# A decoder layer on one core: every loop of the five engines written out

## The chip, the core and the metric

The kernel runs on 1 core of a Trainium2 chip. A core has five engines that run their own instruction streams and meet through semaphores: TensorE (PE in the rows; the loading of its weights is listed apart as PEld), VectorE (DVE), ScalarE (ACT), GpSimd (POOL) and SyncE (SP), which here issues all transfers. The metric is the device time of one execution in microseconds, the median of several runs. The profile comes from one execution on the same core.

## The reference

A pre-norm decoder layer on x of 32 sequences x 64 tokens x 512 numbers, in fp32. Three parts add to x in turn:

```
x = x + attn(layernorm(x))            # autocorrelation by FFT, top 4 delays, softmax, mix of shifted rows
x = x + xattn(layernorm(x), ctx, mask, bias, Wq, Wk, Wv, Wo)     # 32 heads of 128, 64 x 64 scores
x = x + ffn(layernorm(x), packed 4-bit weights)                  # 512 -> 1376 -> 512, gate * sigmoid(gate) * up
```

```
q, k, v = x @ Wq, ctx @ Wk, ctx @ Wv
score = q k^T / sqrt(128) + bias;  probs = softmax(score where mask);  out = (probs v) @ Wo
w[k, n] = q[k, n] * s[g, n] - (z[g, n] + 1) * s[g, n],   g = k // 128
```

## The kernel before

Every fp32 operand of a product is split into two fp16 halves, and `split_mm` (line 92) makes each product as three matmuls per step of the contraction: high x high, high x low, low x high. ScalarE makes the high half out of PSUM or of raw weights, VectorE or POOL the low one.

The program has three phases, one behind the other. Each is written by hand: an engine's stream is a list of steps, and semaphores with counted values order the engines.

- **Mixing** (`mixing_phase`). 2048 tokens in eight pieces of 256, two streams in turn. `half_turns` lists ten halves; halves 3 to 6 are a loop of two passes with two halves each (line 229). A half begins on PE with the turn of the context rows, `low<-ident,xsc` (line 312), where it has one.
- **Attention** (`attention_phase`). Outer: 16 pairs of heads i (`NP`). Inner: 4 groups c of 512 tokens (`NCH`), written out. `pairs` (line 710) makes 15 pairs a loop on each of the five engines and writes the last one out. In one group PE projects q of the next group (`wq_split`), turns the probabilities of this one (`pT_ps`, line 838), projects k (`wk_split`), makes the heads (`oT_ps`), projects v (`wv_split`), makes the next scores, and makes the output (`out_ps`, with `wo_split`). At a pair's first group SP loads the raw weights of the pair after it; they are split in the group c = 2 (`wq`, `wk`, `wv`) and at the pair's end (`wo`). The bias of a group is loaded two groups ahead (line 745), and POOL adds the mask to it (line 783).
- **FFN** (`ffn_phase`). 11 tiles of the 1376 inner columns, 128 wide, the last one 96. PE makes gate and up for four groups of 512 tokens, 96 matmuls per tile. The weights of a tile are 24 small transfers by SP (`load_gate_up`, lines 1278 to 1282: packed numbers, scales and zeros, four rows of groups for each of gate and up), then unpacked by VectorE (lines 1231 to 1244), split by ScalarE (line 1486) and POOL (line 1393). SP issues the transfers of the next tile when VectorE has unpacked the last (`f_wf`), since they go to one buffer. `tiles` (line 1339) writes tile 0 out, makes tiles 1 to 8 a loop of four passes with two tiles each, and writes tiles 9 and 10 out. At the end come the down products: two loops on PE of six and two passes (lines 1560 and 1563), with loops on ScalarE, VectorE and SP that scale, add and store the 16 row tiles.

In a loop the address of a transfer's rows and the value that a wait compares with are worked out from the loop's register by instructions of their own (ISA and REGISTER_ALU in the lists below); a number known when the program is built stands in the instruction.

The loop over the pairs, as every engine writes it:

```
            prologue()
            with eng.Fori(0, NP - 1) as i:
                for c in range(NCH):
                    step(i, c, True)
            for c in range(NCH):
                step(NP - 1, c, c < NCH - 1)
```

Of the kernel before, what the change touches and what calls it, by code (L numbers as in the profile page):

```python
# [27 lines left out]
NCH = TOK // CH  # L28
TT = CH // P
# [3 lines left out]
NP = H // HP  # L33
# [81 lines left out]
def mixing_phase(g):  # L115
# [14 lines left out]
    NQ = TOK // (2 * QC)  # L130
    BK = 2
    with ExitStack() as ctx:
# [79 lines left out]
        def first_tile(u, c):  # L212

            return (2 * c + u) * QT
# [8 lines left out]
        def half_turns(eng, half):  # L223


            half(0, None, None, None, (0, 0))
            half(1, (0, 0), None, None, (1, 0))
            half(2, (1, 0), (0, 0), None, (0, 1))
            with eng.Fori(0, NQ - 2) as c:
                half(2 * c + 3, (0, c + 1), (1, c), (0, c), (1, c + 1))  # L230
                half(2 * c + 4, (1, c + 1), (0, c + 1), (1, c), (0, c + 2))
            c = NQ - 1
            half(2 * c + 1, (0, c), (1, c - 1), (0, c - 1), (1, c))
            half(2 * c + 2, (1, c), (0, c), (1, c - 1), None)
            half(2 * c + 3, None, (1, c), (0, c), None)
# [4 lines left out]
        @block.sync  # L240
        def _(sp):
            xv = d["x"].rearrange("b s d -> (b s) d").rearrange("(t p) d -> p t d", p=P)
            cv = d["ctx_4096"].rearrange("b s d -> (b s) d").rearrange("(t p) d -> p t d", p=P)
            sp.dma_start(x1[:, 0:QT, :], xv[:, 0:QT, :]).then_inc(s_x0, 16)
            sp.dma_start(fwd[:, :, :, :], d["fwd"]).then_inc(s_fwd, 16)
            sp.dma_start(x1[:, QT:2 * QT, :], xv[:, QT:2 * QT, :]).then_inc(s_x1, 16)
            sp.dma_start(inv[:, :, :, :], d["inv"]).then_inc(s_inv, 16)
            sp.dma_start(nyq_fix[:, :], d["nyq_fix"]).then_inc(s_inv, 16)
            sp.dma_start(x1[:, 2 * QT:, :], xv[:, 2 * QT:, :]).then_inc(s_x, 16)
            for u, st in enumerate(streams):  # L250
                sp.dma_start(st.raw[:, :, :], cv[:, bass.ds(first_tile(u, 0), QT), :]).then_inc(st.landed, 16)
            with sp.Fori(0, NQ - 1) as c:
                for u, st in enumerate(streams):
                    sp.wait_ge(st.c_lo, c + 1)
                    sp.dma_start(st.raw[:, :, :], cv[:, bass.ds(first_tile(u, c + 1), QT), :]).then_inc(st.landed, 16)

            sp.wait_ge(streams[1].dftw, BK * NQ)
            load_weight(sp, g, 0, 0)
            load_weight(sp, g, 1, 0)
            sp.wait_ge(streams[1].inverse, QT * NQ)  # L260
            load_weight(sp, g, 2, 0)
            load_weight(sp, g, 3, 0)

        @block.gpsimd
        def _(pool):
# [9 lines left out]
            def half(n, front, back, late, first):  # L275
# [19 lines left out]
                if front:  # L295
                    pool.wait_ge(st.c_hi, c + 1)
                    pool.tensor_tensor(st.xsc[:, 1, :, :], st.raw[:, :, :], st.xsc[:, 0, :, :],
                                       ALU.subtract).then_inc(st.c_lo, 1)

            half_turns(pool, half)  # L300

        @block.tensor
# [330 lines left out]
def load_weight(sp, g, w, i):  # L633

    if w < 3:
        src = g.dram["L0_xattn_W" + "qkv"[w]].rearrange("(k p) n -> p k n", p=P)[:, :, bass.ds(i * W, W)]
    else:
        src = g.dram["L0_xattn_Wo"].rearrange("(h p) n -> p h n", p=P)[:, bass.ds(i * HP, HP), :]
    sp.dma_start(raw_weights(g)[w], src).then_inc(g.s_w[w], 16)


def attention_phase(g):
# [7 lines left out]
    with ExitStack() as ctx:  # L650
# [55 lines left out]
        def pairs(eng, step, prologue):  # L706


            prologue()
            with eng.Fori(0, NP - 1) as i:  # L710
                for c in range(NCH):
                    step(i, c, True)
            for c in range(NCH):
                step(NP - 1, c, c < NCH - 1)
# [53 lines left out]
        @block.gpsimd  # L768
        def _(pool):
            pool.wait_ge(s_mask, 32)  # L770

            pool.tensor_copy(mask[:, :, :], mask8[:, :, :]).then_inc(s_mask_made, 1)
            pool.wait_ge(s_mask_made, 1)
            pool.tensor_scalar(mask[:, :, :], mask[:, :, :], -1.0, BIG, ALU.add, ALU.mult).then_inc(s_mask_made, 1)
            pool.wait_ge(s_mask_made, 2)

            tail.lo(pool)

            def add_mask(i, c):
                pool.wait_ge(s_bias[c % 2], 128 * (2 * i + c // 2 + 1))  # L780
                rows = bias[:, c % 2, :, :, :]
                for h in range(HP):
                    ins = pool.tensor_tensor(rows[:, :, h, :], rows[:, :, h, :], mask[:, c * TT:(c + 1) * TT, :], ALU.add)  # L783
                ins.then_inc(s_biasmask, 1)

            with pool.Fori(0, NP) as i:
                for c in range(NCH):
                    add_mask(i, c)
            pool.wait_ge(g.s_whi, 1)
            pool.tensor_tensor(wgu[:, 0, 1, :, :], wf[:, :, :], wgu[:, 0, 0, :, :], ALU.subtract).then_inc(g.s_wlo, 1)  # L790
            for norm in norms[:-1]:
                norm.lo(pool)
# [494 lines left out]
def ffn_phase(g):  # L1287
# [8 lines left out]
    with ExitStack() as ctx:  # L1296
# [34 lines left out]
        def width(j):  # L1331

            return REST if isinstance(j, int) and j == NT - 1 else P

        def tiles(eng, step):

            step(0, 0, 1)
            looped = (NT - 3) // 2
            with eng.Fori(0, looped) as jj:
                for e in range(2):  # L1340
                    step(2 * jj + 1 + e, 1 - e, 2 * jj + 2 + e)
            for j in range(1 + 2 * looped, NT):
                step(j, j % 2, j + 1 if j < NT - 1 else None)
# [3 lines left out]
        @block.sync  # L1347
        def _(sp):
            def load_d(j):
                w = width(j)  # L1350
                r = w // PACK
                sp.dma_start(draw[0:w, :], d["L0_ffn_down_qweight"][bass.ds(j * ROWS, r), :].unsqueeze(1)
                             .broadcast_to([r, PACK, D])).then_inc(s_d, 16)
                sp.dma_start(dscale[:, :], d["L0_ffn_down_scales"][bass.ds(j, 1), :].broadcast_to([P, D])).then_inc(s_d, 16)
                sp.dma_start(dzraw[:, :], d["L0_ffn_down_zeros"][bass.ds(j, 1), :].broadcast_to([P, D // PACK])
                             ).then_inc(s_d, 16)

            def step(j, parity, nxt):
                if nxt is not None:
                    sp.wait_ge(s_wf, 2 * j + 1)  # L1360
                    load_gate_up(sp, g, nxt, width(nxt))
                    sp.wait_ge(s_wf, 2 * j + 2)
                    load_d(nxt)

            load_d(0)
            tiles(sp, step)
            outv = d["out"].rearrange("b s d -> (b s) d").rearrange("(t p) d -> p t d", p=P)
            with sp.Fori(0, NCH * TT) as t:
                sp.wait_ge(s_sum, t + 1 + 2)
                sp.dma_start(outv[:, bass.ds(t, 1), :], x1[:, bass.ds(t, 1), :]).then_inc(s_store, 16)  # L1370
            sp.wait_ge(s_store, 16 * NCH * TT)
# [47 lines left out]
        def _(dve):  # L1419
# [51 lines left out]
            norm.scale(dve)  # L1471
            norm.normalise(dve)
            tiles(dve, step)
            with dve.Fori(0, NCH * TT // 2) as tt:
                for e in range(2):
                    dve.wait_ge(s_half, 2 * tt + e + 1 + 2)
                    rows = x1[:, bass.ds(2 * tt + e, 1), :].rearrange("p t n -> p (t n)")
                    dve.tensor_tensor(rows, rows, half[:, e, :], ALU.add).then_inc(s_sum, 1)

        @block.scalar  # L1480
        def _(act):
# [41 lines left out]
            act.sem_inc(s_half, 2)  # L1523
            norm.hi(act)
            tiles(act, step)
            with act.Fori(0, NCH * TT // 2) as tt:
                for e in range(2):
                    act.wait_ge(s_down, 2 * tt + e + 1)
                    act.wait_ge(s_sum, 2 * tt + e + 1)
                    act.activation(half[:, e, :], down_ps[:, e, :], ACT.Copy,  # L1530
                                   scale=2.0 ** -(SH_I + SH_W)).then_inc(s_half, 1)

        @block.tensor
        def _(pe):
# [17 lines left out]
            def down(tt):  # L1552
                for e in range(2):
                    pe.wait_ge(s_half, 2 * tt + e + 1)
                    rows = lambda j: slice(0, P if j < NT - 1 else REST)
                    split_mm(pe, down_ps[:, e, :], lambda a, j: inner[rows(j), a, j, bass.ds((2 * tt + e) * P, P)],
                             lambda b, j: wd[rows(j), b, j, :], range(NT)).then_inc(s_down, 1)

            pe.wait_ge(s_inn_lo, NCH * NT - 1 + 2)
            with pe.Fori(0, (NCH - 1) * TT // 2) as tt:  # L1560
                down(tt)
            pe.wait_ge(s_inn_lo, NCH * NT + 2)
            with pe.Fori((NCH - 1) * TT // 2, NCH * TT // 2) as tt:
                down(tt)


# [52 lines left out]
```

## Time and profile before

| what | value |
|---|---|
| runs | 2266.59, 2273.5, 2276.34 us |
| median | 2273.5 us |
| span of the profiled execution, first to last instruction | 2259.0 us |
| instructions in it | 48515 |
| busy: PE, PEld | 2106.6 us (93%), 1181.1 us (52%) |
| busy: DVE, ACT, POOL | 1276.7 us (57%), 733.7 us (32%), 266.9 us (12%) |
| mean granted TensorE clock | 0.971 of full speed |
| phases by PE's first matmul: mixing, attention, FFN, down products | 11, 249, 1884, 2141 us |
| transfers of instructions (queue q8) | 174 packets, 2.85 MB |

The page gives no time of the profiled execution beside its span. Matmuls overlap, and their ends are modelled, so the sum of their durations is more than the time that they take together; idle times between them are read from the timeline. "Issue" as a releaser means that the engine waited for nothing that the profile shows.

### The profile page before, as it was taken

The page shows a single profiled execution, that of the slowest core. Times are in us where ns is not written, and L with a number is a line of the kernel's source. Part 1 is how long each engine was busy: PE and PEld are TensorE (multiplying, and loading weights), DVE is VectorE, ACT ScalarE, POOL GpSimd, SP SyncE. Part 2 cuts the span into 40 slices and gives each one's busy share as a digit, 9 for nine tenths or more (in the row PEclk, how much of TensorE's full clock was granted, in tenths as well). Part 3 has the DMA queues.
Part 4 walks back from the last instruction along what each step waited for, and adds up shares of the span by engine and source line. Part 5 has one row for each costly group of instructions (what it writes and reads, how often), then busy time and mean ns, then how long its engine had stood idle before and what let it go on. Part 6 is the DMA issues. An engine that isn't in the chain of part 4 may idle for free. (4 is left out here: it accounts for less than half of the span.)

```text
span 2259.0 us, 48515 instructions
## 1 busy us (share of the span) xinstructions
PE 2106.6 (93%) x19184; PEld 1181.1 (52%) x19184; DVE 1276.7 (57%) x2298; ACT 733.7 (32%) x1124; POOL 266.9 (12%) x238
## 2 busy tenths in 40 slices
PE   6888899989999999999999999999999998989999
PEld 4666455546555565556555565556555654434444
DVE  6999655545464555545464555545554688565500
ACT  3666332323232332323233332323233333222200
POOL 2333200000000000000000000000000012333300
PEclk8999999999999999999999999999999998999999
DMA  3000311010101101010101101010101001222100
GB/s 140 20 19 10 84 35 50 13 48 11 48 16 48 48 11 49 15 48 11 48 16 47 48 11 49 14 48 11 49 27 36 11 6 40 60 50 56 25 37 37
DMA packets 155579, 81.96 MB, mean 36 GB/s; under 512 B 107293, under 2 KB 143518, under 8 KB 155134
## 3 DMA queue, kind: packets, MB, share of 16 engines
q1 hardware_dynamic: 155390, 78.99, 13.0%
q8 instruction: 174, 2.85, 0.5%
q14 instruction: 15, 0.12, 0.0%
HBM read 74.73 MB, written 4.19 MB: 35 GB/s over the span
## 5 line engine op out<-in xcount | busy, mean ns | idle before, releaser
L92 PE MATMUL proj_ps<-xT,wq_split 128*128 128x512 f16 x1536 | 377.2, 405 | 71.5 <-issue 66.9
L92 PE MATMUL out_ps<-wo_split,headsT 128*128 128x512 f16 x1536 | 352.6, 380 | 0.9 <-DVE x L1059 0.9
L92 PE MATMUL proj_ps<-wv_split,cT 128*128 128x256 f16 x3072 | 346.5, 273 | 0.0
L92 PE MATMUL proj_ps<-cT,wk_split 128*128 128x512 f16 x1536 | 342.6, 379 | 0.7 <-DVE qT L1011 0.7
L92 PEld LDWEIGHTS proj_ps<-wv_split,cT 128*128 128x128 f16 x3072 | 295.4, 98 | 36.6
L92 PEld LDWEIGHTS proj_ps<-xT,wq_split 128*128 128x128 f16 x1536 | 155.9, 103 | 284.5 <-issue 124.0
L783 POOL TENSOR_TENSOR bias<-bias,mask 128x256 f32<-128x256 f32 x128 | 90.9, 731 | 1463.6 <-DMA bias<-in_fside_Bx32xSxS 1463.6
L92 PEld LDWEIGHTS out_ps<-wo_split,headsT 128*128 128x128 f16 x1536 | 139.7, 98 | 185.0 <-DVE x L1059 45.1
L1011 DVE SCALAR_TENSOR_TENSOR kT<-proj_ps,kT 128x512 f16<-128x512 f32 x128 | 88.5, 691 | 261.2 <-ACT kT L924 261.2
L92 PEld LDWEIGHTS proj_ps<-cT,wk_split 128*128 128x128 f16 x1536 | 145.0, 98 | 170.1 <-issue 0.9
L1011 DVE SCALAR_TENSOR_TENSOR qT<-proj_ps,qT 128x512 f16<-128x512 f32 x128 | 88.3, 691 | 255.8 <-ACT qT L924 253.4
L1011 DVE SCALAR_TENSOR_TENSOR v<-proj_ps,v 128x512 f16<-128x512 f32 x128 | 88.4, 691 | 187.8 <-ACT v L924 187.8
L924 ACT ACTIVATE qT<-proj_ps 128x512 f16<-128x512 f32 x128 | 76.1, 596 | 296.0 <-PE proj_ps L92 296.0
L1059 DVE SCALAR_TENSOR_TENSOR x<-out_ps,x 128x512 f32<-128x512 f32 x256 | 169.7, 684 | 0.0
L924 ACT ACTIVATE v<-proj_ps 128x512 f16<-128x512 f32 x128 | 76.4, 597 | 224.9 <-PE proj_ps L92 224.9
L924 ACT ACTIVATE kT<-proj_ps 128x512 f16<-128x512 f32 x128 | 76.4, 597 | 221.0 <-PE proj_ps L92 221.0
L92 PE MATMUL gate_ps<-xT,room 128*128 128x512 f16 (+1 forms) x528 | 126.0, 390 | 21.4 <-POOL room L1393 18.4
L92 PE MATMUL up_ps<-xT,room 128*128 128x512 f16 (+1 forms) x528 | 121.1, 379 | 0.0
L92 PE MATMUL gate_ps<-wd_split,inner 128*128 128x512 f16 (+1 forms) x528 | 114.2, 379 | 0.0
L930 ACT ACTIVATE exps<-scores 128x512 f32<-128x512 f32 x64 | 40.4, 632 | 209.4 <-DVE scores L1028 209.4
L92 PEld LDWEIGHTS gate_ps<-xT,room 128*128 128x128 f16 (+1 forms) x528 | 53.1, 102 | 88.1 <-issue 23.8
L92 PE MATMUL high<-rowsT,room 128*128 128x256 f16 x768 | 87.7, 277 | 0.8 <-issue 0.8
(164 smaller groups left out, 2247.6 us busy)
## 6 DMA issues: line engine op xcount, KB each, us to landing
bias<-in_fside_Bx32xSxS SPq DMA_DIRECT2D x512, 32.0 KB, 2.2
room<-in_L_xattn_Wq SPq DMA_DIRECT2D x16, 512.0 KB, 3.9
room<-in_L_xattn_Wk SPq DMA_DIRECT2D x16, 512.0 KB, 4.9
room<-in_L_xattn_Wv SPq DMA_DIRECT2D x16, 512.0 KB, 5.9
room<-in_L_xattn_Wo SPq DMA_DIRECT2D x16, 512.0 KB, 7.5
out<-x SPq DMA_DIRECT2D x16, 256.0 KB, 2.0
x<-in_x SPq DMA_DIRECT2D x1, 3072.0 KB, 16.8
gu_raw<-in_L_ffn_gate_qweight SPq DMA_DIRECT2D x40, 64.0 KB, 2.3
```

The lines of the kernel that those rows point to most:

```text
L92: mm = eng.matmul(out, lhs(a, k), rhs(b, k), start=(first and n == 0 and m == 0), stop=(last and n == end and m == len(PASSES) - 1))
L783: ins = pool.tensor_tensor(rows[:, :, h, :], rows[:, :, h, :], mask[:, c * TT:(c + 1) * TT, :], ALU.add)
L924: act.activation(proj_target(w, c, h, 0), proj_ps[:, h, :], ACT.Copy, scale=proj_scale(w)).then_inc(s_proj_hi, 1)
L930: act.activation(e[:, :, :], s[:, :, :], ACT.Exp).then_inc(s_exp, 1)
L1011: dve.scalar_tensor_tensor(proj_target(w, c, h, 1), proj_ps[:, h, :], proj_scale(w), proj_target(w, c, h, 0), ALU.mult, ALU.subtract).then ...
L1059: dve.scalar_tensor_tensor(rows, out_ps[:, t % 2, :], 2.0 ** -(SH_V + SH_W), rows, ALU.mult, ALU.add).then_inc(s_added, 1)
```

## The change

Each of the ten places where an engine's instructions were a loop with a register becomes a loop of the program that writes them, so the instructions stand one after the other, as many times as there were passes, and no engine jumps back. Steps and their order stay. Numbers that came from a loop register are now constants.

```diff
             half(2, (1, 0), (0, 0), None, (0, 1))
-            with eng.Fori(0, NQ - 2) as c:
+            for c in range(NQ - 2):
...
-            with sp.Fori(0, NQ - 1) as c:
+            for c in range(NQ - 1):
...
             prologue()
-            with eng.Fori(0, NP - 1) as i:
+            for i in range(NP - 1):
                 for c in range(NCH):
                     step(i, c, True)
...
-            with pool.Fori(0, NP) as i:
+            for i in range(NP):
                 for c in range(NCH):
                     add_mask(i, c)
...
             looped = (NT - 3) // 2
-            with eng.Fori(0, looped) as jj:
+            for jj in range(looped):
                 for e in range(2):
                     step(2 * jj + 1 + e, 1 - e, 2 * jj + 2 + e)
...
-            with sp.Fori(0, NCH * TT) as t:
+            for t in range(NCH * TT):
...
-            with dve.Fori(0, NCH * TT // 2) as tt:
+            for tt in range(NCH * TT // 2):
...
-            with act.Fori(0, NCH * TT // 2) as tt:
+            for tt in range(NCH * TT // 2):
...
-            with pe.Fori(0, (NCH - 1) * TT // 2) as tt:
+            for tt in range((NCH - 1) * TT // 2):
                 down(tt)
             pe.wait_ge(s_inn_lo, NCH * NT + 2)
-            with pe.Fori((NCH - 1) * TT // 2, NCH * TT // 2) as tt:
+            for tt in range((NCH - 1) * TT // 2, NCH * TT // 2):
                 down(tt)
```

On PE, before, the end of the loop over the pairs, with the last out_ps of a pass, the jump back, and the first rows of the last pair, which is reached when the loop ends:

```order
L92 MATMUL out_ps<-wo_split,headsT 128x512 x6
L862 REGISTER_ALU
L92 MATMUL out_ps<-wo_split,headsT 128x512 x6
L710 REGISTER_ALU
L710 COMPARE_AND_BRANCH
L92 MATMUL proj_ps<-xT,wq_split 128x512 x24
L838 MATMUL pT_ps<-ident,probs 64x64 x32
```

On PE, after, the boundary between the first and the second group, which now reads like that of any two groups, also of the last group of a pair and the first of the next:

```order
L92 MATMUL out_ps<-wo_split,headsT 128x512 x24
L92 MATMUL proj_ps<-xT,wq_split 128x512 x24
L838 MATMUL pT_ps<-ident,probs 64x64 x32
L92 MATMUL proj_ps<-cT,wk_split 128x512 x24
L92 MATMUL oT_ps<-probsT,v 128x64 x48
L92 MATMUL proj_ps<-wv_split,cT 128x256 x48
```

The branch and the register work between the matmuls are gone, and the 24 projections follow the 24 matmuls of out_ps directly; no matmul has moved against another.

On SP, before, the first transfers of a tile's gate weights in the loop of the FFN:

```order
L1278 ISA
L1278 DMA gu_raw<-in_L_ffn_gate_qweight 128x1x128
L1280 REGISTER_ALU
L1280 DMA gu_scale<-in_L_ffn_gate_scales 128x128
L1282 ISA
L1282 DMA gu_zraw<-in_L_ffn_gate_zeros 128x16
L1278 ISA
L1278 DMA gu_raw<-in_L_ffn_gate_qweight 128x1x128
```

The same place after:

```order
L1278 DMA gu_raw<-in_L_ffn_gate_qweight 128x1x128
L1280 DMA gu_scale<-in_L_ffn_gate_scales 128x128
L1282 DMA gu_zraw<-in_L_ffn_gate_zeros 128x16
L1278 DMA gu_raw<-in_L_ffn_gate_qweight 128x1x128
L1280 DMA gu_scale<-in_L_ffn_gate_scales 128x128
```

The instruction that worked out an address ahead of each gate transfer is gone; the order of the transfers is the same.

## Rows read from the trace of the kernel before

**Rows 1.** The page: span, and busy time and share of PE.

```profile
span 2259.0 us, 48515 instructions
...
PE 2106.6 (93%) x19184; PEld 1181.1 (52%) x19184; DVE 1276.7 (57%) x2298; ACT 733.7 (32%) x1124; POOL 266.9 (12%) x238
```

**Rows 2.** Waits of the whole span: who waited for whom, us, times, longest.

```profile
PE proj_ps L92 <- issue: 66.9, 28, 3.6
...
PE gate_ps L92 <- POOL room L1393: 18.4, 8, 2.9
...
ACT qT L924 <- PE proj_ps L92: 296.0, 123, 9.4
```

**Rows 3.** Timeline of one jump: start us, us, engine, line, operands [idle before].

```profile
1680.78 5.51 PE L92 MATMUL out_ps<-wo_split,headsT 128*128 128x512 f16 x24
...
1688.37 0.60 PE L92 MATMUL proj_ps<-xT,wq_split 128*128 128x512 f16 x2 [2.09 <-issue]
...
1691.58 7.12 PE L92 MATMUL proj_ps<-xT,wq_split 128*128 128x512 f16 x22 [2.60 <-issue]
...
1698.62 0.69 PE L838 MATMUL pT_ps<-ident,probs 64*64 64x64 f16 x32
```

**Rows 4.** Timeline of PE, the loop's end running on into the last pair.

```profile
1782.31 5.51 PE L92 MATMUL out_ps<-wo_split,headsT 128*128 128x512 f16 x24
...
1787.65 5.34 PE L92 MATMUL proj_ps<-xT,wq_split 128*128 128x512 f16 x24
...
1792.93 0.69 PE L838 MATMUL pT_ps<-ident,probs 64*64 64x64 f16 x32
```

**Rows 5.** Timeline of PE, the first pass's turn of the probabilities.

```profile
275.44 0.69 PE L838 MATMUL pT_ps<-ident,probs 64*64 64x64 f16 x32 [0.56 <-DVE probs L1046]
```

**Rows 6.** Windows round the first jump and behind the last; third from last PEclk.

```profile
364.00:378.00 14.00, 9.34 (x61) 3.58 (x59) 4.54 (x8) 2.75 (x4) 0.00 (x0) 0.76 0.57 169
...
1699.00:1787.00 88.00, 88.00 (x953) 51.46 (x948) 48.88 (x80) 28.92 (x45) 5.62 (x8) 1.00 0.05 12
```

**Rows 7.** Timeline of PE in the mixing phase, the starts of three halves.

```profile
94.19 1.05 PE L312 MATMUL low<-ident,xsc 128*128 128x128 f16 x16 [1.64 <-issue]
...
121.14 1.05 PE L312 MATMUL low<-ident,xsc 128*128 128x128 f16 x16 [1.57 <-issue]
...
148.02 1.05 PE L312 MATMUL low<-ident,xsc 128*128 128x128 f16 x16 [1.65 <-issue]
```

**Rows 8.** Timeline of SP (SPq) and VectorE: gate/up transfers, first and last.

```profile
262.40 0.57 SPq L1278 DMA_DIRECT2D gu_raw<-in_L_ffn_gate_qweight  x1
...
275.52 0.43 SPq L1282 DMA_DIRECT2D gu_zraw<-in_L_ffn_up_zeros  x1
...
1909.76 0.60 SPq L1278 DMA_DIRECT2D gu_raw<-in_L_ffn_gate_qweight  x1
...
1924.82 0.38 SPq L1282 DMA_DIRECT2D gu_zraw<-in_L_ffn_up_zeros  x1
...
1957.05 0.56 SPq L1278 DMA_DIRECT2D gu_raw<-in_L_ffn_gate_qweight  x1
...
1971.03 0.38 SPq L1282 DMA_DIRECT2D gu_zraw<-in_L_ffn_up_zeros  x1
...
1973.99 0.75 DVE L1231 TENSOR_SCALAR gu_raw<-gu_raw,shift_k 128x1024 int32<-128x1024 int32 x1 [4.80 <-DMA gu_zraw<-in_L_ffn_up_zeros]
...
1979.85 0.55 SPq L1278 DMA_DIRECT2D gu_raw<-in_L_ffn_gate_qweight  x1
```

**Rows 9.** Timeline of PE, the down products.

```profile
2140.70 114.19 PE L92 MATMUL gate_ps<-wd_split,inner 128*128 128x512 f16 x528
```

**Rows 10.** Timeline of POOL, the bias and mask after the last jump.

```profile
1700.89 1.41 POOL L783 TENSOR_TENSOR bias<-bias,mask 128x256 f32<-128x256 f32 x2 [33.18 <-DMA bias<-in_fside_Bx32xSxS]
```

**Rows 11.** DMA queues: packets, MB, share; whole span, then 1698.62 to 1787.6.

```profile
q8 instruction: 174, 2.85, 0.5%
...
q8 instruction: 8, 0.13, 0.6%
```

## The prediction

> **What bounds the kernel now.** I read the page first. The span is 2259.0 us and TensorE (PE) is busy for 93% of it [rows 1], so whatever is to be gained must be found in the 152 us in which PE stands idle, or in matmuls that ran at the lower clock. The waits come next: of PE's own idle time one entry stands out, 66.9 us in 28 pieces ahead of the projections that read wq_split, put down to "issue", that is, to nothing another engine or a transfer released; the second is 18.4 us in 8 pieces ahead of gate_ps, put down to POOL [rows 2]. ScalarE waits for PE, 296.0 us on the query's projections alone, so it has slack and PE sets the pace there [rows 2]. Then I looked for where the 28 pieces lie. They come in pairs, 14 times, at the step back from the last group c of the pair loop to its first: PE ends out_ps, waits 2.09 us, runs two matmuls, waits 2.60 us, and runs the other 22 in 7.12 us [rows 3]. The loop of 15 passes has 14 steps back. The same sequence of work stands once without a jump, where the last pass leaves the loop and runs on into the written-out last pair: no idle time at all, and all 24 matmuls in 5.34 us [rows 4].
>
> **The change, part by part.** First the *pair loop on PE*. From the first pass's turn of the probabilities (pT_ps, c = 0) at 275.44 to that of the fifteenth at 1698.62 lie 14 passes, each with one jump: 1423.18 / 14 = 101.66 us [rows 3, 5]. From there to the same turn of the last pair, with the fall-through between, lie 1792.93 - 1698.62 = 94.31 us [rows 3, 4]. A jump therefore costs 7.35 us, and 14 of them 102.8 us. Of this 66.9 us is the idle time and the other 35.9 us the clock: in a stretch around a jump the granted clock is 0.76 on the mean, so part of it ran at 1.2 GHz, while the next 88 us are at 1.00 with PE busy for all 88.00 [rows 6]. PE stood still before that fall and nowhere else in the pass. Written out, all 14 boundaries read like the fall-through. I take the whole 102.8 us; the lower bound is the idle time alone, 66.9.
>
> Here a rule speaks against so much. The Trainium skill, page "Advanced Engine Details and Errata", section "Control Flow Timing", gives a compare-and-branch about 108 ns; by it 14 jumps would be worth some 1.5 us (an estimate from that page) and the kernel would end near 2264 us. The trace differs at this loop. It is near that rule at a shorter one: the mixing loop runs twice, and its one jump lies between the starts at 94.19 and 121.14, 26.95 us apart with 1.57 us idle before the second; the following half, which has no jump before it, starts 26.88 us later with 1.65 us idle [rows 7]. So I give the *mixing loop* nothing. The same skill, page "Runtime: NRT & Kernel Launch", section "Instruction fetch mechanics", says that a jump to code outside the buffered window waits for a transfer of instructions, which would part the two loops; no row here shows which code was buffered, and the sum does not use it.
>
> Second the *FFN loop*. PE's 8 waits there are for the next tile's weights, and behind these stands SP: in the loop it issues 24 transfers per tile, from 1957.05 to 1971.03, 13.98 us from the first to the last; VectorE's unpacking starts at 1973.99, when the last has landed. In the written-out prologue the same 24 take from 262.40 to 275.52, 13.12 us, where no register is worked out ahead of a transfer [rows 8]. That is 0.86 us a tile. Tiles 2 to 9 are loaded inside the loop, so 8 x 0.86 = 6.9 us. In the first pass of the loop tile 2 took 15.06 us [rows 8], 1.1 more than later; if this is one-off cost that goes with the loop, it adds about 2 for that pass's two tiles. PE needs 114.19 / 528 x 96 = 20.8 us for a tile's 96 matmuls at the rate of the down products [rows 9], and SP's chain is longer, 13.98 + 2.96 to VectorE's start and 5.86 more until the next tile's first issue at 1979.85, 22.80 in all [rows 8], so the gain does reach PE. I take 8 us; bounds 0 (every tile is now seen for the first time and pays 1.1 us like tile 2, 13.12 + 1.1 against 13.98) and 18.4 (all of PE's waits).
>
> Third the *rest*, at nothing. The down loops hold 528 matmuls in 114.19 us without a gap [rows 9]: five and one jumps that cost nothing seen. Register work and jumps of VectorE, ScalarE and POOL lie under PE, for whom they wait [rows 2]; without that cover, what they could add lies between nothing and the 0.86 us that SP's 24 issues show for theirs. The bias transfers come earlier by what PE gains, but so do the steps that need them. POOL adds the bias loaded behind the weights at 1700.89 [rows 10]; it is read two groups after the scores of that time, and a group is 94.31 / 4 = 23.6 us, so it stays ready even with 7.35 us less. SP's store loop waits for VectorE's sums.
>
> The sum: 102.8 + 8 = 110.8 us. The span would be 2148, and with what lies around it unchanged (the median of the three runs, 2273.5, is 14.5 above the span; the page lists no other time for the profiled execution), the time is 2273.5 - 110.8 = 2163 us.
>
> **The rivals.**
> *Only the idle time returns.* With the jump gone something that was hidden under the stall shows: VectorE still has the split of wo to do at each boundary. Then 66.9 + 8 comes back: 2199 us. For it: that split stands exactly there. Against it: the fall-through has the same split and PE waits for nothing.
>
> *The stall is not the jump's.* At each of the 14 boundaries the next pair's weights are also loaded, and at the fall-through they are not. If the transfers or the change of weights hold PE, the waits stay and only the FFN's 8 us come: 2265 us, no change that can be measured. The Trainium skill's branch times cited above would give nearly the same. Against it: the transfers fill the raw buffer, while PE reads the split copy, which VectorE finished a group earlier, and the waits are "issue"; for the second wait of a pair, which may overlap the transfers, this is weaker.
>
> *New code costs what the jump cost.* The other side: written out, PE reads instructions it never returns to. The instruction queue brought 174 packets in all, and 28 waits of 66.9 / 28 = 2.39 us stand at jumps; if each of the other 146 packets cost as much, that is 349 us, and 2511 us. It would be slower from 111 / 146 = 0.76 us a packet. Against it: within the pass 8 packets arrive in 89 us [rows 11] and PE is busy for 88.00 of 88.00 there [rows 6]; these are read ahead. The section of the Trainium skill on instruction fetch named above says that blocks of code in sequence are fetched ahead; the trace agrees, with 8 packets and no wait.
>
> **How the numbers follow.** The forecast gets 0.87: its terms are differences between rows of one trace. The idle time alone gets 0.06, the stall that stays 0.04, and new code that costs 0.03. The forecast's own range has the FFN from 0 to 18.4 and the attention within 5 us, with some 8 us for the spread of the runs on either side: 2148 to 2185; it leaves out about 0.15 with the rivals. A measurement of this kernel tells about 0.5% from no change, 11 us; by the cases faster has 0.93, the same 0.04, slower 0.03.
>
> **What would show it.** Right: PE's "issue" wait ahead of wq_split is gone, the 22 matmuls behind a boundary take 4.9 us instead of 7.12, every pass takes 94.3 us, the granted clock stays at 1.00 from 280 us on to the end of the attention, and SP's 24 issues take 13.1 us with PE's wait for POOL at about half. Wrong: any "issue" wait of PE at places where there was none, or groups longer than 23.6 us because an engine that had the stall to catch up is now late (VectorE's wo split, or POOL's bias). The FFN term is wrong if SP's issues stay at 14 us, or if the landing takes longer by as much.

## The result and the profile after

The changed kernel takes 2151.52 us (median of four runs, 2150.31 to 2157.89), against 2272.37 us for the kernel before in the same session: a ratio of 0.9483, 95% interval 0.9458 to 0.9509. That is 120.9 us saved where 110.8 were forecast, and 11.5 us below the forecast time of 2163, inside its range of 2148 to 2185 and near its lower end.

The page of the changed kernel, its span and engines and the two instruction queues, answers to [rows 1] and [rows 11]:

```profile
span 2149.1 us, 43805 instructions
...
PE 2068.1 (96%) x19184; PEld 1175.2 (55%) x19184; DVE 1278.7 (60%) x2298; ACT 734.1 (34%) x1124; POOL 276.7 (13%) x238
...
q8 instruction: 151, 2.47, 0.5%
q14 instruction: 38, 0.31, 0.0%
```

PE has the same 19184 matmuls. Its busy time fell by 38.5 us, because matmuls that ran at 1.2 GHz behind each jump now run at 2.4; 38.1 us of it lie between the two turns of the probabilities that the table below sets apart. The waits of the whole span answer to [rows 2]:

```profile
ACT qT L924 <- PE proj_ps L92: 193.2, 123, 2.0
...
PE gate_ps L92 <- POOL room L1393: 12.3, 6, 2.5
...
PE proj_ps L92 <- issue: 0.5, 1, 0.5
```

The 28 pieces of 66.9 us ahead of the projections are one piece of 0.5 us. ScalarE's wait for PE is shorter by 102.8 us: it stood behind PE at the jumps. PE's wait for POOL fell from 18.4 us in 8 pieces to 12.3 in 6, to two thirds and not to half.

PE's timeline shows the first turn of the probabilities, then the boundary into the fifteenth pair, which [rows 3] show with its jump, then the last pair's turn of the probabilities, the start of the FFN and the down products (start, us, operands, idle time before):

```profile
275.79 0.69 PE L838 MATMUL pT_ps<-ident,probs 64*64 64x64 f16 x32 [0.84 <-DVE probs L1046]
...
1583.49 5.47 PE L92 MATMUL out_ps<-wo_split,headsT 128*128 128x512 f16 x24
...
1588.80 5.34 PE L92 MATMUL proj_ps<-xT,wq_split 128*128 128x512 f16 x24
...
1594.07 0.69 PE L838 MATMUL pT_ps<-ident,probs 64*64 64x64 f16 x32
...
1688.23 0.69 PE L838 MATMUL pT_ps<-ident,probs 64*64 64x64 f16 x32
...
1779.42 2.75 PE L92 MATMUL gate_ps<-xT,room 128*128 128x512 f16 x12 [1.20 <-DVEq L1468]
...
2031.10 114.19 PE L92 MATMUL gate_ps<-wd_split,inner 128*128 128x512 f16 x528
```

The boundary now reads like the fall-through of [rows 4]: all 24 matmuls in 5.34 us, no idle time. From its turn of the probabilities to the last pair's lie 94.16 us. The windows show the same at large (PE's busy time after the width; third from last the granted clock):

```profile
300.00:1700.00 1400.00, 1400.00 (x14753) 809.79 (x14752) 797.30 (x1314) 467.51 (x716) 88.24 (x118) 1.00 0.13 34
```

PE is busy for 1400.00 of 1400.00 us at a granted clock of 1.00. Where the time came from, by differences of starts in the two profiled executions (before, then after):

| part | before | after | difference |
|---|---|---|---|
| start to the first turn of the probabilities | 275.44 | 275.79 | +0.4 |
| from there to the last pair's turn | 1517.49 | 1412.44 | -105.1 |
| from there to the FFN's start | 91.43 | 91.19 | -0.2 |
| FFN's start to the end of the span | 374.64 | 369.68 | -5.0 |
| span | 2259.0 | 2149.1 | -109.9 |

The spans differ by 109.9 us, the times by 120.9. The first experiment says where the other 11 lie. In the FFN, SP's transfers for one tile, VectorE's first unpacking behind them and the next tile's first issue answer to [rows 8]:

```profile
1872.95 0.54 SPq L1278 DMA_DIRECT2D gu_raw<-in_L_ffn_gate_qweight  x1
...
1886.00 0.43 SPq L1282 DMA_DIRECT2D gu_zraw<-in_L_ffn_up_zeros  x1
...
1889.57 0.75 DVE L1231 TENSOR_SCALAR gu_raw<-gu_raw,shift_k 128x1024 int32<-128x1024 int32 x1 [4.62 <-DMA gu_zraw<-in_L_ffn_up_zeros]
...
1895.28 0.54 SPq L1278 DMA_DIRECT2D gu_raw<-in_L_ffn_gate_qweight  x1
```

The issues of this tile take 13.05 us, as forecast, but the landing ends 3.57 us after the last issue, where it was 2.96, and not every tile issues as fast. Tile by tile (2 to 9, first to last issue) it was 15.06, 14.96, 13.98, 14.11, 14.00, 14.11, 13.98, 14.11 before and is 13.05, 13.80, 14.05, 13.05, 13.35, 13.08, 13.92, 13.05 now: the mean falls from 14.29 to 13.42 us. The mean step from tile to tile falls by less, from 23.27 to 22.70, since what follows the issues rose from 8.98 to 9.28.

### The profile page after: what moved, and what is told of

Read it like the earlier page. It is cut to its first block and busy times, and to the rows that moved or that the text cites. A ratio compares the mean times of both kernels' runs of the same rounds, so it can differ in the third digit from the quotient of the medians.

```text
span 2149.1 us, 43805 instructions
## 1 busy us (share of the span) xinstructions
PE 2068.1 (96%) x19184; PEld 1175.2 (55%) x19184; DVE 1278.7 (60%) x2298; ACT 734.1 (34%) x1124; POOL 276.7 (13%) x238
## 3 DMA queue, kind: packets, MB, share of 16 engines
q8 instruction: 151, 2.47, 0.5%
## 5 line engine op out<-in xcount | busy, mean ns | idle before, releaser
L92 PE MATMUL proj_ps<-xT,wq_split 128*128 128x512 f16 x1536 | 343.5, 380 | 4.3 <-DVE wq_split L1005 3.8
L783 POOL TENSOR_TENSOR bias<-bias,mask 128x256 f32<-128x256 f32 x128 | 96.7, 776 | 1352.4 <-DMA bias<-in_fside_Bx32xSxS 1352.3
L92 PEld LDWEIGHTS proj_ps<-xT,wq_split 128*128 128x128 f16 x1536 | 150.5, 98 | 186.8 <-DVE wq_split L1005 4.3
L92 PE MATMUL gate_ps<-xT,room 128*128 128x512 f16 (+1 forms) x528 | 126.0, 390 | 15.9 <-POOL room L1393 12.3
L935 ACT ACTIVATE probs<-exps 128x512 f16<-128x512 f32 x64 | 40.3, 630 | 143.8 <-DVE exps L1041 143.8
```

The costliest lines, as they stand in the source:

```text
L92: mm = eng.matmul(out, lhs(a, k), rhs(b, k), start=(first and n == 0 and m == 0), stop=(last and n == end and m == len(PASSES) - 1))
L935: act.activation(ps[:, c % 2, 0, :, :], e[:, :, :], ACT.Copy).then_inc(s_prob_hi, 1)
```

## The experiments

Four kernels shared the runs of the kernel before at 2269.28 us, the other four at 2268.37.

**The kernel before, once more.** No edit.

> The kernel before, unchanged. Theory: the 11 us by which the gain in time (121 us) was more than the gain in span (110 us) comes from the one profiled execution of before, which was shorter than the timed ones; every run of the changed kernel is 1.8 us above its span. So here too the time is 1.8 us above the span, and the spans lie at 2264 to 2274 us. Rival: in the kernel before some 14 us lie outside the span, so the spans are near 2259 with times near 2273.

Ten runs of it have a median of 2270.39 us (2266.18 to 2276.68), ratio 1.0005 [0.9991, 1.0019]. Each lies 1.8 to 3.0 us above its own span; the profiled one is 2274.72 us with a span of 2272.9. So no 14.5 us lie around the span. The execution profiled first was a short one: its span of 2259.0 us is below that of each of the 30 other executions of this kernel whose spans are known, 2262.0 to 2274.7. The same views of this one (waits; timeline; window over the mixing):

```profile
PE proj_ps L92 <- issue: 68.9, 28, 3.8
```

```profile
283.59 0.69 PE L838 MATMUL pT_ps<-ident,probs 64*64 64x64 f16 x32 [0.58 <-DVE probs L1046]
```

```profile
40.00:250.00 210.00, 183.95 (x1434) 127.01 (x1433) 182.16 (x406) 119.96 (x190) 63.86 (x27) 0.93 0.06 21
```

The first turn of the probabilities comes 8.15 us later than in [rows 5]; over this window the granted clock is 0.93, where it was 0.99 in the first profile. The attention takes 5.8 us more and the FFN 0.1 less, together the 13.9 us between the two spans. The mixing scatters without any change to it: in all profiles of kernels whose mixing still loops the first turn lies between 275.4 and 283.6 (leaving aside the two below whose work ahead of it is altered), where it is written out between 275.8 and 281.9.

**Only PE's pair loop written out.** The other engines keep their loops, GpSimd its own one over the 16 pairs among them. The kernel before, with this:

```diff
-            with eng.Fori(0, NP - 1) as i:
-                for c in range(NCH):
-                    step(i, c, True)
+            if flat:
+                for i in range(NP - 1):
+                    for c in range(NCH):
+                        step(i, c, True)
...
-            pairs(pe, step, prologue)
+            pairs(pe, step, prologue, flat=True)
```

> The kernel before with the loop over the pairs written out on TensorE alone; the other four engines keep all loops. Theory (TensorE's own jump over a long body): no issue wait ahead of the projections that read wq_split, 94.3 us a pair, and the time falls by 103 to 117 us to 2155 to 2169; the FFN stays as before, 375 us from the first gate product to the end. Rival (the weights' transfers at each boundary, or the jumps of the engines that feed TensorE): the 28 issue waits stay and the time is 2272.

Measured: 2162.95 us (2161.41 to 2172.2), ratio 0.9538 [0.9507, 0.957], span 2159.6. Its waits:

```profile
PE gate_ps L92 <- POOL room L1398: 17.5, 8, 3.5
...
PE proj_ps L92 <- issue: 0.5, 1, 0.5
```

One loop on one engine is worth 106.3 us, 7.6 per jump, most of the change. The next pair's weights are loaded as before, so the waits were not theirs, and that rival falls. The wait for POOL in the FFN is nearly what it was. Queue q8 moves 141 packets here and 174 with the loop [rows 11]: the 14 jumps read 33 packets that code in a row doesn't, 2.4 each. By the two medians the other nine places are then worth 11.4 us (2162.95 - 2151.52); the two profiles put 6.1 of it in the FFN (375.75 against 369.68 us from its start to the end), and the rest lies ahead of it, where executions scatter.

**Only PE's pair loop put back.** The changed kernel, with this:

```diff
+            if looped:
+                with eng.Fori(0, NP - 1) as i:
+                    for c in range(NCH):
+                        step(i, c, True)
...
-            pairs(pe, step, prologue)
+            pairs(pe, step, prologue, looped=True)
```

> The changed kernel with the loop over the pairs put back on TensorE alone. Theory: the 28 issue waits are back with 60 to 75 us, the mean granted clock falls to 0.97, and the time is 2151.5 plus 103 to 117, 2255 to 2269. Rival (other engines' jumps): 2152, no issue waits.

Measured: 2207.32 us (2202.54 to 2215.29), ratio 0.9723 [0.9688, 0.9758], span 2206.7. The theory missed by some 50 us: a jump costs 55.8 / 14 = 4.0 us here and not 7.4. The waits, and one boundary:

```profile
PE proj_ps L92 <- issue: 36.4, 14, 3.8
```

```profile
460.99 5.48 PE L92 MATMUL out_ps<-wo_split,headsT 128*128 128x512 f16 x24
...
468.83 5.35 PE L92 MATMUL proj_ps<-xT,wq_split 128*128 128x512 f16 x24 [2.36 <-issue]
...
474.12 0.69 PE L843 MATMUL pT_ps<-ident,probs 64*64 64x64 f16 x32
```

There is one wait per jump and not two: the stop after two matmuls of [rows 3] is gone. Body, weights and jumps are the same; what moved is where in PE's code the loop begins, since the mixing ahead of it is now written out. The new theory, not shown by this run: a jump to code that PE no longer holds waits for the block in which the loop's head lies. In the kernel before the head would lie close to a block's end, so PE runs two matmuls and waits for the next block as well.

**The loop's head moved.** The kernel before, with 64 increments of a semaphore ahead of PE's attention:

```diff
+                for _ in range(64):
+                    settle(pe, g)
                 project(0, 0, 0)
```

> The kernel before with 64 short instructions (increments of a semaphore that nobody waits for) put on TensorE ahead of the attention's first projection; the loop stays. In the run with TensorE looped and the rest written out each jump had one issue wait (14, 36.4 us) instead of two, and cost half. Theory: where the loop's first instruction lies in a block of code decides how many blocks a jump waits for; 64 instructions move it away from a block's end, so 14 waits with 34 to 38 us, 4.0 us a jump, and 2270 - 14 x 4 = 2214 us. Rival: the second wait comes from another engine's loop or the weights' transfers; then 28 waits and 2270 to 2275.

Measured: 2220.67 us (2219.74 to 2221.81), ratio 0.9792 [0.9771, 0.9813]. More instructions, and 47.7 us faster. Its waits, and two of the places in PE's timeline, the start of the attention and a jump:

```profile
PE proj_ps L92 <- issue: 42.2, 15, 11.3
```

```profile
259.49 8.08 PE L92 MATMUL proj_ps<-xT,wq_split 128*128 128x512 f16 x24 [11.32 <-issue]
...
475.91 7.04 PE L92 MATMUL proj_ps<-xT,wq_split 128*128 128x512 f16 x24 [2.04 <-issue]
```

The piece of 11.32 us is the pad itself, 7.5 us more than the 3.8 that PE waits at that place without it. Without that piece, 14 waits of 30.9 us are left, one per jump. Taking the 7.5 us away, the kernel would be at 2213 us, 55 faster than before for the 14 waits that went: 3.9 us each. So the position of the loop's code decides whether PE waits once or twice; nothing else of the loop was touched. Its part on blocks stays open: only this one shift was tried, and the queue q8 still moves 172 packets, so a wait went and hardly any reading.

**A body that is short enough.** The kernel before, all loops in place, with

```diff
-def split_mm(eng, out, lhs, rhs, steps, first=True, last=True):
+def split_mm(eng, out, lhs, rhs, steps, first=True, last=True, PASSES=PASSES):
```

and PASSES[:2] at the five calls in the attention, so that a pass of PE's pair loop has 704 matmuls and not 992.

> The kernel before with all loops, and two instead of three matmuls per split product in the attention (low x high is left out there), so that a pass of TensorE's pair loop has 704 matmuls with their weight loads instead of 992. Theory (a jump waits only when the body is too long to be held): no issue wait ahead of the projections at the boundaries of the pairs. Rival (every jump of this loop waits, whatever its length): 14 or 28 waits of 2.4 us. The time itself falls by some 450 us or less for the work left out.

Measured: 1813.87 us (1812.06 and 1815.68), ratio 0.7997 [0.7973, 0.802]; most of that is the work left out. What counts is the first jump and the queue:

```profile
q8 instruction: 27, 0.44, 0.1%
```

```profile
347.87 1.04 PE L92 MATMUL out_ps<-wo_split,headsT 128*128 128x512 f16 x4 [0.16 <-DVE x L1059]
348.75 3.62 PE L92 MATMUL proj_ps<-xT,wq_split 128*128 128x512 f16 x16
352.29 0.69 PE L838 MATMUL pT_ps<-ident,probs 64*64 64x64 f16 x32
```

PE jumps back as before, 14 times, and no wait of "issue" stands ahead of any projection. The whole execution reads 27 packets of instructions and not 174, so the body isn't read again in each pass. The jump is free where the body is held. How long the other body is, the changed kernel's queue tells, over the 15 passes from 276 to 1688 us:

```profile
q8 instruction: 118, 1.93, 0.6%
```

That is 7.9 packets or 0.129 MB a pass. The Trainium skill, page "Runtime: NRT & Kernel Launch", section "Instruction fetch mechanics", gives PE room for 128 KiB of instructions in blocks of 16 KiB and says that a jump to code outside a window of two pages waits for a transfer. The trace agrees that there is such a wait, and the packets are of that size. It does not agree with two pages: the short body, by 704 / 992 of 7.9 packets an estimated 5.6, jumps without a wait. By the page's 128 KiB, an estimate, the long body of 0.129 MB would just go in, and here it isn't held. Which part of it is still there at the jump, and at which length between 704 and 992 matmuls it turns, no run here finds.

**Fewer jumps.** The kernel before, three pairs to a pass of PE's loop, so 4 jumps:

```diff
-            with eng.Fori(0, NP - 1) as i:
+            with eng.Fori(0, (NP - 1) // per_pass) as ii:
+                for e in range(per_pass):
...
```

> The kernel before with three pairs written out in each pass of TensorE's loop: 5 passes, 4 jumps instead of 14; the other engines' loops stay. Theory (the price is per jump): 8 issue waits, 20 us of them, and 2270 - 10 x 7.9 = 2191 us, where 7.9 is (2269.3 - 2151.5 - 7) / 14. Rival (the price is per pair, by weights or other engines): 28 waits and 2270.

Measured: 2190.94 us (2187.71 to 2192.67), ratio 0.9655 [0.9632, 0.9677]. The waits:

```profile
PE proj_ps L92 <- issue: 18.1, 8, 2.6
```

Eight pieces for four jumps; against the kernel with none, 28.0 / 4 = 7.0 us per jump. The price goes by the jumps, though each pass brings three times the code.

**Only SP's loop over the FFN tiles put back.** The changed kernel, with this:

```diff
+            if loop:
+                with eng.Fori(0, looped) as jj:
+                    for e in range(2):
+                        step(2 * jj + 1 + e, 1 - e, 2 * jj + 2 + e)
...
-            tiles(sp, step)
+            tiles(sp, step, loop=True)
```

> The changed kernel with the loop over the FFN's tiles put back on SyncE alone. Theory (the address work ahead of each transfer sets the FFN's gain): the 24 issues of a tile take 14.0 us again in passes 2 to 4, a tile's period is 23.3 instead of 22.7 us, and the FFN takes 374.5 instead of 369.7 us, so the time is 2156. Rival (the FFN's 5 us come from the jumps of VectorE, ScalarE and GpSimd): 2151.5 with the period at 22.7.

Measured: 2160.61 us (2157.39 to 2163.9), ratio 0.9517 [0.9491, 0.9544], span 2156.9. The wait for POOL is back:

```profile
PE gate_ps L92 <- POOL room L1398: 17.7, 8, 3.1
```

That is 9.1 us above the changed kernel. From the FFN's start to the end the profile has 376.25 us, 6.6 more, with issues of 13.95 to 14.85 us a tile; the rest of the difference lies in parts that this edit doesn't touch. So the FFN's gain is SP's, not that of the other engines' loops there.

**Fewer transfers.** The changed kernel, with the scales of four row groups in one transfer and the zeros in another, 12 transfers per tile and not 24:

```diff
-            sp.dma_start(scale[:, b, 0:w], g.dram[f"L0_ffn_{name}_scales"][k:k + 1, bass.ds(j * P, w)]
-                         .broadcast_to([P, w])).then_inc(g.s_gu, 16)
+        sp.dma_start(scale[:, rows_of, 0:w], g.dram[f"L0_ffn_{name}_scales"][:, bass.ds(j * P, w)]
+                     .unsqueeze(0).broadcast_to([P, KT, w])).then_inc(g.s_gu, 16)
...
```

> The changed kernel with the scales and the zeros of a tile's four row groups loaded by one transfer each, 12 transfers per tile instead of 24. Theory (SyncE's issue sets the pace of the FFN's tiles): the issue of a tile falls from 13.05 to about 6.5 us, so TensorE no longer waits for weights in the tiles, a tile takes 20.7 instead of 22.7 us, and the time is 2151.5 - 8 x 2.0 = 2135.5. Rival (landing or unpacking then set the same pace, since the larger transfers land later): 2151.

Measured: 2138.87 us (2136.31 to 2142.6), ratio 0.9426 [0.9405, 0.9447], whose interval ends below that of the changed kernel: it is faster than the kernel before and than the changed one. SP's timeline for one tile, the waits, and a window in the FFN:

```profile
1869.80 2.47 SPq L1278 DMA_DIRECT2D gu_raw<-in_L_ffn_gate_qweight  x4
...
1876.64 0.51 SPq L1283 DMA_DIRECT2D gu_zraw<-in_L_ffn_up_zeros  x1
...
1890.52 2.47 SPq L1278 DMA_DIRECT2D gu_raw<-in_L_ffn_gate_qweight  x4
```

```profile
PE gate_ps L92 <- POOL room L1394: 2.6, 1, 2.6
```

```profile
1900.00:2000.00 100.00, 100.00 (x465) 45.38 (x464) 74.63 (x121) 31.24 (x49) 40.43 (x30) 1.00 0.23 54
```

A tile is issued in 6.84 us, tiles follow each other every 20.72 us, the 20.8 us that the prediction worked out for PE's own 96 matmuls, and PE is busy for 100.00 of 100.00. From the FFN's start to the end the profile has 355.46 us, 14.2 less than in the changed kernel. With SP out of the way PE sets the pace in the FFN too.

## Why the prediction came out as it did

**The pair loop** was right in its place and mechanism, and nearly in its size: 102.8 us forecast, 105.1 between the two profiles, 106.3 timed alone. A pass takes 94.2 us now. Its terms both came back, 66.9 us of idle time and 38.1 of PE's busy time (35.9 were put down to the clock), and the rival of the idle time alone falls with the 1400.00 us at a clock of 1.00. What the prediction had as a fixed price of a jump isn't one: 7.0 to 7.6 us where the position of the code makes PE wait twice, 3.9 to 4.0 where it waits once, nothing seen where the body is held.

**New code** costs PE nothing seen: 151 packets were read, and PE was never idle in 1400 us. That rival falls. But new code does cost SP something in the FFN.

**The mixing loop** at nothing was right. In the changed kernel, PE's timeline at the starts of the three halves that [rows 7] shows has

```profile
94.49 1.05 PE L312 MATMUL low<-ident,xsc 128*128 128x128 f16 x16 [1.64 <-issue]
...
121.43 1.05 PE L312 MATMUL low<-ident,xsc 128*128 128x128 f16 x16 [1.65 <-issue]
...
148.38 1.05 PE L312 MATMUL low<-ident,xsc 128*128 128x128 f16 x16 [1.65 <-issue]
```

with steps of 26.94 and 26.95 us, against 26.95 and 26.88.

**The FFN** was mis-sized: 8 us forecast, 5.0 between the profiles, 6.6 in the profile with SP's loop alone put back (9.1 in its time, which takes in parts that the edit doesn't touch). Over tiles 2 to 9 the issues gained 7.0 us, 8 x (14.29 - 13.42), and what follows them gave 2.4 back, 8 x 0.30; why that grew stays open. The step that failed is the extra cost of the loop's first pass, which the prediction let go with the loop. Tiles 2 and 3 fell from 15 us to 13.05 and 13.80, but tiles 4 and 8 still take 14.05 and 13.92. The traces show what goes with this cost: code that arrives. In SP's timeline of tile 8 one issue is stretched, beside one of the same kind:

```profile
1944.19 0.54 SPq L1278 DMA_DIRECT2D gu_raw<-in_L_ffn_gate_qweight  x1
...
1945.88 1.37 SPq L1278 DMA_DIRECT2D gu_raw<-in_L_ffn_gate_qweight  x1
```

A packet of queue q8 arrives between 1945.75 and 1946.00. Of the 240 gate and up issues of tiles 1 to 10 five take longer than 0.62 us (0.88 to 1.41), and at each of the five an instruction packet of q8 or q14 arrives within 0.4 us of its start. In the kernel before it is three issues (0.82 to 1.42), in tiles 1 to 3, each with its packet; in tiles 4 to 10 no packet arrives while SP issues, and no issue is stretched. So the cost goes with code as it is read in, PE's (q8) as well as that of q14, and writing the loops out spreads it over the tiles: the prediction's lower bound for the FFN came true in part. That the packets cause it was not tried by an experiment.

**The rest** at nothing was right: the down products hold their 528 matmuls in 114.19 us, to the digit the time of [rows 9], and from the last pair to the FFN's start the two differ by 0.2 us. That the span came out so near (110.8 us forecast, 109.9 measured) is in part luck: the pair loop gave 2.3 us more than forecast and the FFN 3.0 less.

**What lies around the span** is the other step that failed, and the larger one. The prediction took the median's 14.5 us above the one profiled span as a fixed part and carried it over. It is 1.8 us in the profiled run of every kernel here whose time is known; the rest was the scatter of executions, and the profiled one was the shortest on record. The kernel before mostly runs with a span near 2268, in which the jumps take more (7.6 us each by the timed pair) and the mixing more (the first turn at up to 283.6). The changed kernel's profiled run, 2150.89 us with a span of 2149.1, lies near its median. So 11 us that were thought to stay did not: a forecast of 2148 + 1.8 = 2150 would have come within 2 us, but for a reason that one profile of before couldn't show, since the scatter of the mixing could as well have fallen on the other kernel.

## What to carry over

A loop whose body is longer than what the engine still holds at its end pays at every step back, and the price is read from the trace: a wait for "issue" behind the jump that the fall-through out of the same loop doesn't have, plus the matmuls that run at the lower clock after it. A short loop pays nothing seen, so it is the long body on the engine that sets the pace, and register work ahead of transfers on a queue that others wait for, that are worth writing out. Code written out is not free on such a queue either: it arrives packet by packet, and a transfer issued at that moment took 0.9 to 1.4 us where others took 0.4 to 0.6. Before the time of one profiled execution is set beside a median of others, look at how far executions of the same kernel scatter; a difference between them isn't overhead.

## What was unexpected of the hardware

The price of a jump hangs on where the loop's code stands: 64 instructions put ahead of it, which did nothing and cost 7.5 us themselves, made the kernel 47.7 us faster. The packets of queue q8, whose number follows PE's code, are 16 KB on the mean (2.47 MB in 151), those of queue q14, which stays at 15 packets in every kernel in which only PE's code was changed, 8 KB (0.31 MB in 38). In the FFN, SP's issues are stretched where packets of either queue arrive, PE's too, as told above. And the mixing phase, at the same instructions, varies by 8 us between executions with its granted clock, 0.99 or 0.93 over the same 210 us.
